# Key scaling between the steps of a matrix iteration, and layer-norm statistics per row block instead of in pairs

## The chip, the cores and the metric

The kernel runs on all 8 cores of one Trainium2 chip. Each core holds one of the 8 sequences of the batch (8192 rows of 1024 numbers) and runs the same program; no core exchanges data with another. The time is device microseconds of the slowest core.

## The reference

Three sublayers follow one another on `x`, each over a layer norm: half of a gated feed-forward layer, a delta-rule attention with an MLP, and the same feed-forward layer again.

```
x = x + 0.5 * ffn(layernorm(x))
x = x + attn(layernorm(x))          # attn has its own layer norms inside
x = x + 0.5 * ffn(layernorm(x))

def delta(x):                       # inside attn
    q, k, v = split(x @ gates_w + gates_b)
    lr = x @ lr_w + lr_b
    k = k / norm(k)
    A = tril(k k^T, -1) + I         # T x T
    u = solve_triangular(A, v)
    y = (q k^T) @ (lr * u)          # over all T
    return y @ out_w + out_b
def attn(x):
    x = x + delta(layernorm(x));  return x + relu(layernorm(x) @ w1 + b1) @ w2 + b2
def ffn(x):                         # x_prev is x moved by one row
    r = sigmoid((mu_r*x + (1-mu_r)*x_prev) @ W_r)
    return r * (square(relu((mu_k*x + (1-mu_k)*x_prev) @ W_k)) @ W_v)
```

## The kernel before

The work of a core is cut into 16 macro tiles of 512 rows, each of four blocks `j` of 128 rows. Three stages run one after the other, each over all 16 tiles, with a barrier over all engines between them: A0 is the first feed-forward layer (it writes `X1S` to HBM), A1 is the recurrence of the delta rule (it writes the queries `QTS` to HBM and keeps the states `S` and `G` in SBUF), and B makes the attention's output, the MLP and the second feed-forward layer.

The kernel is written with a small recorder of its own. `p.op(engine, fn, deps)` appends one instruction to an engine and returns a token (engine, count). Each engine executes its list in the order in which it was recorded, and a dependency becomes a wait on the other engine's semaphore. `emit_stream` (L88 to L123) has one more rule: before each instruction an engine also waits for its own semaphore, up to the last of its instructions that anybody waits for. So whatever is recorded earlier on an engine holds what is recorded later, also where the two have nothing to do with each other.

In A1 a tile goes through these steps. The rows are normalised and transposed (L959 to L593), `q` and `k` are projected (L991), and for each block the Gram matrix of `k` is scaled by the inverse norms (L1043 to L1117, the norms stay in `B_sb`). Then the inverse of the four 128x128 triangles is found by six Newton steps (the loop `it`, from L1127 on). One step is a ping-pong of TensorE and VectorE: four matmuls into `PW` (L1133), an addition on VectorE that makes `nb_Q`, which lies in `nb_A` (L1140), four matmuls into `PX` (L1150) and four into `PW` (L1162), and two copies that make `nb_M` (L1169) and `nb_MT` (L1173). After the six steps each block's keys are scaled: eight multiplications of `kT` by `B_sb` on VectorE (L1181), eight transposes into `PT` on TensorE (L583, in the helper `transpose8`) and eight copies to `khat` on VectorE (L593). Only then come the large products of the recurrence, `rec_vks` first (L1205: `v` of block 0 into `PA`), which begin with 16 matmuls that do not read `kT`. `khat` is read at the tile's end (L1327, L1357).

In B a tile starts with two loads, 2 MB of `x1i2` issued by SyncE and 1 MB of `qTin` issued by ScalarE's queue. `ln_stats_pair` (L640) then records the statistics of the layer norm of blocks 0 and 1, and again of 2 and 3: two sums on VectorE (L646), two squares with an accumulated sum on ScalarE (L651), small VectorE operations (L656 to L662), Ln and Exp on ScalarE (L667, L675) and a last small one on VectorE (L678). Behind them is the product `y` of the state `G_b` and `qTin`: eight chunks `jq` of eight matmuls (L1536), in turn into the PSUM banks `PW` and `PX`, each copied to `yT` by ScalarE (L1545), which frees the bank for the chunk after the next. Then, in two halves of two blocks: `norm_to` (L687) writes the normalised rows `a0b` on ScalarE (L689), 16 matmuls with `outw_s` (L1568) and two for the bias (L1575) make the output in `PA`, VectorE adds the two (L1580), and the sum's own layer norm follows in the single form `ln_stats` (sum L602, square L605, L610 to L616, Ln L621, Exp L628, L631) with its normalisation L1593, transposes and copies (L583, L593). The MLP (L1613, L1643) ends each half, with another layer norm and transposes (L699) into `ln3T`. The second feed-forward layer closes the tile: its mix on VectorE (L727 to L737) and its products (L769, L795, L816), with a sigmoid on ScalarE (L804).

The single form `ln_stats` makes its square wait for its sum (the last dependency of `t_sq`), which the pair form does not; otherwise the two have the same operations, the pair form with two numbers in each small one. The pair form has its own little tiles `stp`, the single form four slots of `stt`, by `j % 4`.

Of the kernel before, what the change touches and what calls it, by code (L numbers as in the profile page):

```python
# [181 lines left out]
def build(T=8192, dbg=False, stop_after=None, a1_parts=127, b_parts=255):  # L182
# [41 lines left out]
    with root:  # L224
# [412 lines left out]

        bstt_pair = [Buf(), Buf()]

        def ln_stats_pair(srcs, deps_l, pslot, second_ln=False):  # L640
            b0 = 16 * pslot
            bs = bstt_pair[pslot]
            n = len(srcs)
            t_red = []
            for i, (s_ap, dx) in enumerate(zip(srcs, deps_l)):
                t_red.append(p.op("vector", (lambda s_ap, i, b0: lambda e: e.reduce_sum(  # L646
                    stp[:, b0 + i:b0 + i + 1], s_ap, axis=AX.X))(s_ap, i, b0),
                    deps=dx + (bs.wdeps() if i == 0 else [])))
            t_sq = []
            for i, (s_ap, dx) in enumerate(zip(srcs, deps_l)):  # L650
                t_sq.append(p.op("scalar", (lambda s_ap, i, b0: lambda e: e.activation(  # L651
                    out=sqd[:, 0:C], in_=s_ap, func=AF.Square,
                    accum_out=stp[:, b0 + 2 + i:b0 + 3 + i]))(s_ap, i, b0),
                    deps=dx + bsqd[0].wdeps() + (bs.wdeps() if i == 0 else [])))
                bsqd[0].wc(t_sq[-1])
            t_mean = p.op("vector", (lambda b0, n: lambda e: e.tensor_scalar(  # L656
                out=stp[:, b0 + 4:b0 + 4 + n], in0=stp[:, b0:b0 + n], scalar1=1.0 / C,
                scalar2=None, op0=ALU.mult))(b0, n), deps=t_red)
            t_mm2 = p.op("vector", (lambda b0, n: lambda e: e.tensor_mul(
                stp[:, b0 + 6:b0 + 6 + n], stp[:, b0 + 4:b0 + 4 + n],  # L660
                stp[:, b0 + 4:b0 + 4 + n]))(b0, n), deps=[t_mean])
            t_var = p.op("vector", (lambda b0, n: lambda e: e.scalar_tensor_tensor(  # L662
                out=stp[:, b0 + 8:b0 + 8 + n], in0=stp[:, b0 + 2:b0 + 2 + n],
                scalar=1.0 / C, in1=stp[:, b0 + 6:b0 + 6 + n], op0=ALU.mult,
                op1=ALU.subtract))(b0, n), deps=[t_sq[-1], t_mm2])
            if not second_ln:
                t_ln = p.op("scalar", (lambda b0, n: lambda e: e.activation(  # L667
                    out=stp[:, b0 + 10:b0 + 10 + n], in_=stp[:, b0 + 8:b0 + 8 + n],
                    func=AF.Ln, bias=ccols[:, 0:1]))(b0, n), deps=[t_var, cc])
            else:  # L670
                t_ln = p.op("scalar", (lambda b0, n: lambda e: e.activation(
                    out=stp[:, b0 + 10:b0 + 10 + n], in_=stp[:, b0 + 8:b0 + 8 + n],
                    func=AF.Ln, scale=ccols[:, 4:5], bias=ccols[:, 5:6]))(b0, n),
                    deps=[t_var, cc])
            t_sc = p.op("scalar", (lambda b0, n: lambda e: e.activation(  # L675
                out=stp[:, b0 + 12:b0 + 12 + n], in_=stp[:, b0 + 10:b0 + 10 + n],
                func=AF.Exp, scale=ccols[:, 1:2]))(b0, n), deps=[t_ln])
            t_nb = p.op("vector", (lambda b0, n: lambda e: e.scalar_tensor_tensor(  # L678
                out=stp[:, b0 + 14:b0 + 14 + n], in0=stp[:, b0 + 4:b0 + 4 + n],
                scalar=-1.0, in1=stp[:, b0 + 12:b0 + 12 + n], op0=ALU.mult,  # L680
# [1076 lines left out]
```

How the kernel before makes its waits and increments, by code:

```python
        def emit_stream(eng_api, engine):  # L96
            max_w = defaultdict(int)
            crossing = sorted(waited[engine])
            ci = 0
            count = 0
            dcnt = defaultdict(int)
            dci = defaultdict(int)
            for o in streams[engine]:
                if not o.dma:
                    while ci < len(crossing) and crossing[ci] <= count:
                        v = crossing[ci]
                        if max_w[engine] < v < o.seq:
                            eng_api.wait_ge(sems[engine], v)
                            max_w[engine] = v
                        ci += 1
                else:
                    s = o.dma
                    cr = dcross[s]
                    while dci[s] < len(cr) and cr[dci[s]] <= dcnt[s]:
                        v = cr[dci[s]]
                        if max_w[s] < v:
                            eng_api.wait_ge(dma_sems[s], v)
                            max_w[s] = v
                        dci[s] += 1
                    dcnt[s] += 16
                for (s, v) in o.deps:
                    if v > max_w[s]:
                        eng_api.wait_ge(sems[s] if s in ENGINES else dma_sems[s], v)
                        max_w[s] = v
                inst = o.fn(eng_api)
                if o.dma:
                    inst.then_inc(dma_sems[o.dma], 16)
                else:
                    inst.then_inc(sems[engine], 1)
                    count += 1
```

## Time and profile before

| | us |
|---|---|
| median of the runs (2) | 10187.42 (10162.03 to 10212.81) |
| the profiled execution, its own time | 10152.04 |
| its span, slowest core (5) | 10150.3 |
| spans of all cores | 10122.0 to 10150.3 |
| TensorE busy with matmuls | 5447.8 (54%) |
| VectorE busy | 2899.3 (29%) |
| ScalarE busy | 2370.6 (23%) |

Time outside the span is 1.7 us, so the span is the time. No engine is busy for more than 54% of it, so the shares of busy time name no bound. The kernel is a chain that goes from engine to engine, and the question of each stage is which wait ends last in it. All of the trace below is of core 5, the slowest; PE is TensorE's matmuls, DVE VectorE, ACT ScalarE.

### The profile page before, as it was taken

To read this page: it belongs to the slowest core of one execution; us is meant where nothing else is said; L and a number is where in the kernel's file an instruction comes from. 1 tells how busy PE (TensorE), PEld (TensorE's weight loads), DVE (VectorE), ACT (ScalarE), POOL (GpSimd) and SP (SyncE) were. 2 spreads that over 40 slices of the span, in tenths; PEclk is the share of its full clock that TensorE was granted. 3 is DMA by queue.
4 is the path that set the end of the run, shared out by engine and by line. 5 is a ranking of instruction groups with operands and counts; after the bars stand their busy time and mean duration, and the time that the engine had idled before them with its cause. 6 is when DMAs were issued, how large, how long until landed. Compare 5 with 4: busy or idle time off the path is not lost.

```text
span 10150.3 us, 80747 instructions; the slowest of 8 cores (10122.0 to 10150.3 us)
## 1 busy us (share of the span) xinstructions
PE 5447.8 (54%) x24105; PEld 2266.0 (22%) x24105; DVE 2899.3 (29%) x7377; ACT 2370.6 (23%) x3735; POOL 0.2 (0%) x4
## 2 busy tenths in 40 slices
PE   2455545555555555555555533555555555555555
PEld 1122222222222222222222211222222222222222
DVE  0334344222222222222222202222222222222222
ACT  3232332211111111111111122222222222222222
POOL 0000000000000000000000000000000000000000
PEclk9877777777777777777777766777776777777777
DMA  3212212000000000000000021000000000000000
GB/s 106 74 60 70 67 59 67 32 13 13 13 13 13 13 13 13 13 13 13 13 13 13 9 73 39 21 21 21 21 21 21 21 21 23 21 21 23 22 22 23
DMA packets 101498, 294.85 MB, mean 29 GB/s; under 512 B 7631, under 2 KB 40655, under 8 KB 100057
## 3 DMA queue, kind: packets, MB, share of 16 engines
q1 hardware_dynamic: 55130, 201.60, 5.8%
q10 hardware_dynamic: 45952, 88.09, 2.8%
q8 instruction: 214, 3.51, 0.1%
q14 instruction: 202, 1.65, 0.1%
HBM read 205.77 MB, written 83.89 MB: 29 GB/s over the span
## 4 chain that ended last, share of the span: by engine, by line
PE 50%; DVE 21%; ACT 11%; issue 10%; DMA 6%; DVEq 1%; ACTq 0%; SPq 0%; PEldq 0%
PE PA L795 5%; PE PB L816 5%; PE PA L1568 3%; PE PT L583 3%; ACT sqd L605 3%; DVE stt L602 3%; PE PB L1643 3%; PE PW L991 3%; PE PW L769 3%; PE PX L991 2%; PE PX L769 2%; PE PB L1223 2%; PE PA L1223 2%; PE PW L1613 2%; DMA x1i<-X1S 2%
## 5 line engine op out<-in xcount | busy, mean ns | idle before, releaser
L583 PE MATMUL PT<-ident_b,a1nb 128*128 128x128 bf16 x1024 | 129.5, 306 | 971.4 <-ACT a1nb L699 524.9
L769 PE MATMUL PW<-xkT,wk_s 128*128 128x512 bf16 x512 | 171.4, 495 | 554.9 <-DVE xkT L737 310.5
L1536 PE MATMUL PW<-qTin,G_b 128*128 128x512 bf16 x512 | 171.6, 496 | 498.7 <-DMA qTin<-QTS 303.8
L605 ACT ACTIVATE sqd<-x1i 128x1024 bf16<-128x1024 f32 x128 | 135.2, 1056 | 1124.3 <-DVE stt L602 1071.8
L1295 DVE TENSOR_SCALAR wt<-ut,lr_c 128x512 bf16<-128x512 bf16 x64 | 22.6, 353 | 1169.8 <-ACT ut L1286 1169.8
L1568 PE MATMUL PA<-outw_s,yT 128*128 128x512 bf16 x1024 | 319.5, 481 | 24.0 <-ACT yT L1545 13.4
L583 PEld LDWEIGHTS PT<-ident_b,a1nb 128*128 128x128 bf16 x1024 | 99.1, 138 | 1031.1 <-issue 1031.1
L769 PE MATMUL PW<-a1nT,wk_s 128*128 128x512 bf16 x512 | 148.1, 441 | 322.3 <-DVE a1nT L737 310.0
L583 PE MATMUL PT<-ident_b,a0nb 128*128 128x128 bf16 x512 | 64.8, 307 | 470.7 <-ACT a0nb L966 470.7
L991 PE MATMUL PW<-a0nT,wg_s 128*128 128x512 bf16 x1024 | 268.3, 409 | 51.9 <-PE PX L991 29.4
L1643 PE MATMUL PB<-w_s,hT 128*128 128x512 bf16 x1024 | 269.5, 423 | 31.1 <-ACT hT L1623 22.9
L1655 DVE TENSOR_TENSOR a1b<-a1b,PB 128x1024 f32<-128x1024 f32 x64 | 78.2, 1221 | 706.0 <-PE PB L1650 706.0
L1683 DVE SCALAR_TENSOR_TENSOR a1b<-PB,hT 128x1024 f32<-128x1024 f32 x64 | 78.4, 1225 | 682.4 <-PE PB L816 682.4
L848 DVE SCALAR_TENSOR_TENSOR x1b<-PB,r_sb 128x1024 f32<-128x1024 f32 x64 | 78.4, 1225 | 641.2 <-PE PB L816 635.7
L991 PE MATMUL PX<-a0nT,wg_s 128*128 128x512 bf16 x1024 | 243.2, 380 | 31.6 <-PE PW L991 29.2
L1580 DVE TENSOR_TENSOR a1b<-a0b,PA 128x1024 f32<-128x1024 f32 x64 | 78.2, 1222 | 580.5 <-PE PA L1575 580.5
L816 PE MATMUL PB<-wv_s,qTin 128*128 128x512 bf16 x1024 | 234.2, 382 | 16.6 <-PE PA L795 16.6
L795 PE MATMUL PA<-wr_s,yT 128*128 128x512 bf16 x1024 | 234.2, 382 | 14.9 <-PE PB L816 12.5
L816 PE MATMUL PB<-wv_s,kactT 128*128 128x512 bf16 x1024 | 231.2, 379 | 16.6 <-PE PA L795 16.6
L795 PE MATMUL PA<-wr_s,xrT 128*128 128x512 bf16 x1024 | 231.2, 379 | 14.8 <-PE PB L816 12.5
L1267 ACT ACTIVATE b_sb<-PA 128x512 bf16<-128x512 f32 x32 | 19.1, 597 | 920.8 <-PE PA L1223 907.5
L1223 PE MATMUL PB<-S_b,kT 128*128 128x512 bf16 x512 | 193.0, 377 | 71.5
(244 smaller groups left out, 9519.9 us busy)
## 6 DMA issues: line engine op xcount, KB each, us to landing
x0b<-X SPq DMA_DIRECT2D x64, 512.0 KB, 3.8
x0add<-X SPq DMA_DIRECT2D x64, 512.0 KB, 4.5
X1S<-x1b SPq DMA_DIRECT2D x64, 512.0 KB, 2.9
x1i<-X1S SPq DMA_DIRECT2D x64, 512.0 KB, 3.4
x1i<-X1S SPq DMA_DIRECT2D x16, 2048.0 KB, 9.6
OUT<-a0b SPq DMA_DIRECT2D x64, 512.0 KB, 2.7
QTS<-khat ACTq DMA_DIRECT2D x16, 1024.0 KB, 4.5
qTin<-QTS ACTq DMA_DIRECT2D x16, 1024.0 KB, 5.8
```

The lines of the kernel that those rows point to most:

```text
L583: trs.append(p.op("tensor", (lambda k: lambda e: e.transpose(PT[:, 128 * k:128 * (k + 1)], src_fn(k), ident_b[:, :]))(k), deps=deps))
L602: t_sum = p.op("vector", (lambda src_ap, s0: lambda e: e.reduce_sum(stt[:, s0:s0 + 1], src_ap, axis=AX.X))(src_ap, s0), deps=deps_x + bs.w ...
L605: t_sq = p.op("scalar", (lambda src_ap, s0: lambda e: e.activation(out=sqd[:, 0:C], in_=src_ap, func=AF.Square, accum_out=stt[:, s0 + 1:s0 ...
L769: mms.append(p.op("tensor", (lambda bank, dk, ck: lambda e: e.matmul(bank[:, :], wk_t[:, C * ck + 128 * dk:C * ck + 128 * (dk + 1)], xkT_t ...
L795: rmms.append(p.op("tensor", (lambda j, h, ck: lambda e: e.matmul(PA[:, 512 * h:512 * (h + 1)], xrT_t[:, 512 * ck + 128 * j:512 * ck + 128 ...
L816: vmms.append(p.op("tensor", (lambda j, h, dk: lambda e: e.matmul(PB[:, 512 * h:512 * (h + 1)], kactT_t[:, 512 * dk + 128 * j:512 * dk + 1 ...
L991: mms.append(p.op("tensor", (lambda bank, dk, ck, off: lambda e: e.matmul(bank[:, :], wg_s[:, 3 * C * ck + off + 128 * dk:3 * C * ck + off ...
L1223: mms.append(p.op("tensor", (lambda bank, j, h, ik, is_stop: lambda e: e.matmul(bank[:, 512 * h:512 * (h + 1)], kT[:, 512 * ik + 128 * j:5 ...
L1536: mms.append(p.op("tensor", (lambda bank, jq, ik: lambda e: e.matmul(bank[:, :], G_b[:, C * ik + 128 * jq:C * ik + 128 * (jq + 1)], qTin[: ...
L1568: mms.append(p.op("tensor", (lambda j, h, jv: lambda e: e.matmul(PA[:, 512 * h:512 * (h + 1)], yT[:, 512 * jv + 128 * j:512 * jv + 128 * ( ...
L1613: mms.append(p.op("tensor", (lambda bank, dk, ck, half: lambda e: e.matmul(bank[:, 0:256], w1_s[:, C * ck + 128 * dk:C * ck + 128 * (dk + 1)],
L1643: mms.append(p.op("tensor", (lambda j, h, dk: lambda e: e.matmul(PB[:, 512 * h:512 * (h + 1)], hT[:, 512 * dk + 128 * j:512 * dk + 128 * ( ...
```

## The change

Two things are moved. In A1 the scaling, transposing and copying of one block's keys becomes the function `do_kscale`, which is called at the end of each of the first four Newton steps instead of four times after the sixth. In B the paired statistics before the product `y` go; each block's statistics are made in the single form within the loop over the blocks, ahead of its normalisation. The instructions of both parts stay as they were but for this form. The small tile `stp` goes with the two helpers. All line numbers behind L248 move by 1 to 60.

```diff
-        def ln_stats_pair(srcs, deps_l, pslot, second_ln=False):
...
-        def norm_to(src_ap, deps_x, sc_ap, nb_ap, out_ap, bout, stoks, pslot):
...
+            def do_kscale(j):
+                last_sc = None
+                for ik in range(NCT):
+                    deps = [bkT.w, bB_sb.w] + (bkT.rs[-1:] if bkT.rs else [])
+                    last_sc = p.op("vector", (lambda j, ik: lambda e: e.tensor_mul(
...
+                transpose8(
...
+                    [last_sc], bkhat)
+                bkT.rc(bkhat.w)
             for it in range(6 if a1_parts & 1 else 0):
...
                 bnMT.wc(t_MT)
-            for j in range(4 if a1_parts & 1 else 0):
-                last_sc = None
...
+                if (a1_parts & 1) and it < 4:
+                    do_kscale(it)
...
             bqT.wc(t_qi)
-            st_a0 = {}
-            for pj in range(2):
-                js = (2 * pj, 2 * pj + 1)
-                stoksA, outsA = ln_stats_pair(
-                    [x1i2[:, C * js[0]:C * (js[0] + 1)], x1i2[:, C * js[1]:C * (js[1] + 1)]],
-                    [[bx1i2.w], [bx1i2.w]], pj)
...
               for j in (2 * half, 2 * half + 1):
                 asl = j % 2
-                stoksA, sc_ap, nb_ap, pjA = st_a0[j]
-                t_a0 = norm_to(x1i2[:, C * j:C * (j + 1)], [bx1i2.w], sc_ap, nb_ap,
-                               a0b[:, C * asl:C * (asl + 1)], ba0[asl], stoksA, pjA)
+                stoks, sc_ap, nb_ap = ln_stats(x1i2[:, C * j:C * (j + 1)], [bx1i2.w],
+                                               j % 4)
+                t_a0 = p.op("scalar", (lambda j, asl, sc_ap, nb_ap: lambda e: e.activation(
+                    out=a0b[:, C * asl:C * (asl + 1)], in_=x1i2[:, C * j:C * (j + 1)],
+                    func=AF.Identity, scale=sc_ap, bias=nb_ap))(j, asl, sc_ap, nb_ap),
+                    deps=stoks + [bx1i2.w] + ba0[asl].wdeps())
```

On TensorE in A1, from the sixth Newton step on, the order before is this (`PT<-ident_b,kT` are the transposes of the keys, 32 for the four blocks, and the last row is the first product of the recurrence):

```order
L1133 MATMUL PW<-nb_M,nb_AT 128x128 x4
L1150 MATMUL PX<-nb_A,nb_MT 128x128 x4
L1162 MATMUL PW<-nb_MT,nb_A 128x128 x4
L583 MATMUL PT<-ident_b,kT 128x128 x32
L1205 MATMUL PA<-wg_s,a0nT 128x512 x16
```

In the changed kernel the same place, from the fourth step on (the lines are 1 to 60 lower: L1089, L1106 and L1118 are the three products of a step, L582 the transposes, L1148 the recurrence):

```order
L1089 MATMUL PW<-nb_M,nb_AT 128x128 x4
L1106 MATMUL PX<-nb_A,nb_MT 128x128 x4
L1118 MATMUL PW<-nb_MT,nb_A 128x128 x4
L582 MATMUL PT<-ident_b,kT 128x128 x8
L1089 MATMUL PW<-nb_M,nb_AT 128x128 x4
L1106 MATMUL PX<-nb_A,nb_MT 128x128 x4
L1118 MATMUL PW<-nb_MT,nb_A 128x128 x4
L1089 MATMUL PW<-nb_M,nb_AT 128x128 x4
L1106 MATMUL PX<-nb_A,nb_MT 128x128 x4
L1118 MATMUL PW<-nb_MT,nb_A 128x128 x4
L1148 MATMUL PA<-wg_s,a0nT 128x512 x16
```

Eight transposes now stand behind each of the first four steps, and the recurrence follows the sixth step directly. VectorE's list moves in the same way: eight multiplications and eight copies behind each of the first four `nb_MT`.

On ScalarE in B, from the load of `qTin` at a tile's start, the order before is this (`sqd,stp<-x1i` are the squares, `stp<-stp,ccols` Ln and Exp, `yT` the copies of the product):

```order
L1515 DMA qTin<-QTS 128x8x512
L651 ACTIVATE sqd,stp<-x1i 128x1024 x2
L667 ACTIVATE stp<-stp,ccols 128x2
L675 ACTIVATE stp<-stp,ccols 128x2
L651 ACTIVATE sqd,stp<-x1i 128x1024 x2
L667 ACTIVATE stp<-stp,ccols 128x2
L675 ACTIVATE stp<-stp,ccols 128x2
L1545 ACTIVATE yT<-PW 128x512
```

The same place in the changed kernel (L1480 are the copies to `yT`, L604, L620 and L627 the square, Ln and Exp of the single form):

```order
L1458 DMA qTin<-QTS 128x8x512
L1480 ACTIVATE yT<-PW 128x512
L1480 ACTIVATE yT<-PX 128x512
L1480 ACTIVATE yT<-PW 128x512
L1480 ACTIVATE yT<-PX 128x512
L1480 ACTIVATE yT<-PW 128x512
L1480 ACTIVATE yT<-PX 128x512
L1480 ACTIVATE yT<-PW 128x512
L1480 ACTIVATE yT<-PX 128x512
L604 ACTIVATE sqd,stt<-x1i 128x1024
L620 ACTIVATE stt<-stt,ccols 128x1
L627 ACTIVATE stt<-stt,ccols 128x1
```

The eight copies of `y` now stand first, and block 0's statistics behind them.

On VectorE in B, between block 0 and block 1, the order before is this (`a1nT<-PT` are the copies of block 0's transposes, L1580 the addition that makes block 1's `a1b`):

```order
L616 TENSOR_SCALAR stt<-stt 128x1
L631 TENSOR_SCALAR stt<-stt 128x1
L593 COPY a1nT<-PT 128x128 x8
L1580 TENSOR_TENSOR a1b<-a0b,PA 128x1024
L602 TENSOR_REDUCE stt<-a1b 128x1
```

The same place in the changed kernel (L592 are the copies, L1520 the addition):

```order
L592 COPY a1nT<-PT 128x128 x8
L601 TENSOR_REDUCE stt<-x1i 128x1
L609 TENSOR_SCALAR stt<-stt 128x1
L612 TENSOR_TENSOR stt<-stt 128x1
L615 TENSOR_SCALAR stt<-stt 128x1
L630 TENSOR_SCALAR stt<-stt 128x1
L1520 TENSOR_TENSOR a1b<-a0b,PA 128x1024
```

Block 1's sum and its four small operations now stand between the copies and the addition.

## Rows read from the trace of the kernel before

**Rows 1.** Line L1536 in B: what its engine sat idle for (us, times).
```profile
  ACT yT L1545: 186.7, 16
```
**Rows 2.** Timeline, PE, B tile m = 7: start, us, engine line operation, [idle before <-releaser].
```profile
7900.90 3.57 PE L1536 MATMUL PW<-qTin,G_b 128*128 128x512 bf16 x8 [5.90 <-DMA qTin<-QTS]
7904.62 2.10 PE L1536 MATMUL PX<-qTin,G_b 128*128 128x512 bf16 x8
7918.34 3.57 PE L1536 MATMUL PW<-qTin,G_b 128*128 128x512 bf16 x8 [11.62 <-ACT yT L1545]
...
7930.74 1.89 PE L1536 MATMUL PX<-qTin,G_b 128*128 128x512 bf16 x8 [0.26 <-PE PW L1536]
7933.46 3.61 PE L1568 MATMUL PA<-outw_s,yT 128*128 128x512 bf16 x16 [0.84 <-ACT yT L1545]
```
**Rows 3.** Timeline, ACT, the same tile.
```profile
7907.41 1.06 ACT L651 ACTIVATE sqd<-x1i 128x1024 bf16<-128x1024 f32 x1 [15.11 <-DMA x1i<-X1S]
...
7910.91 1.28 ACT L667 ACT_TABLE_LOAD   x1 [1.12 <-DVE stp L662]
7912.21 0.30 ACT L667 ACTIVATE stp<-stp,ccols 128x2 f32<-128x2 f32 x1
...
7917.60 0.60 ACT L1545 ACTIVATE yT<-PW 128x512 bf16<-128x512 f32 x1
...
7932.72 0.60 ACT L1545 ACTIVATE yT<-PX 128x512 bf16<-128x512 f32 x1 [1.54 <-PE PX L1536]
7933.47 1.24 ACT L689 ACTIVATE a0b<-x1i,stp 128x1024 f32<-128x1024 f32 x1
```
**Rows 4.** Timeline, DVE and ACT, the same tile, from block 0's addition to block 1's.
```profile
7937.99 1.22 DVE L1580 TENSOR_TENSOR a1b<-a0b,PA 128x1024 f32<-128x1024 f32 x1 [20.27 <-PE PA L1575]
7939.31 1.22 DVE L602 TENSOR_REDUCE stt<-a1b 128x1 f32<-128x1024 f32 x1
7940.62 1.06 ACT L605 ACTIVATE sqd<-a1b 128x1024 bf16<-128x1024 f32 x1 [5.92 <-DVE stt L602]
...
7943.28 1.24 ACT L1593 ACTIVATE a1nb<-a1b,stt 128x1024 bf16<-128x1024 f32 x1 [0.41 <-DVE stt L631]
...
7945.79 1.14 DVE L593 COPY a1nT<-PT 128x128 bf16<-128x128 bf16 x8 [2.60 <-PE PT L583]
...
7952.19 1.22 DVE L1580 TENSOR_TENSOR a1b<-a0b,PA 128x1024 f32<-128x1024 f32 x1 [5.26 <-PE PA L1575]
```
**Rows 5.** Timeline, PE and DVE, A1 tile m = 8: a Newton step, the sixth, the key scaling.
```profile
4002.88 0.69 DVE L1173 CAST nb_MT<-PW 128x512 bf16<-128x512 f32 x1 [0.17 <-DVE nb_M L1169]
...
4004.41 0.69 DVE L1140 TENSOR_TENSOR nb_A<-PW,twoi 128x512 bf16<-128x512 f32 x1 [0.84 <-PE PW L1133]
...
4017.75 0.59 PE L1162 MATMUL PW<-nb_MT,nb_A 128*128 128x128 bf16 x4
4018.57 0.69 DVE L1173 CAST nb_MT<-PW 128x512 bf16<-128x512 f32 x1 [0.17 <-DVE nb_M L1169]
4019.36 1.71 DVE L1181 TENSOR_TENSOR kT<-kT,B_sb 128x128 bf16<-128x128 bf16 x8
4021.21 1.01 PE L583 MATMUL PT<-ident_b,kT 128*128 128x128 bf16 x8 [2.88 <-DVE kT L1181]
4022.40 1.14 DVE L593 COPY khat<-PT 128x128 bf16<-128x128 bf16 x8 [1.33 <-PE PT L583]
4023.65 1.71 DVE L1181 TENSOR_TENSOR kT<-kT,B_sb 128x128 bf16<-128x128 bf16 x8
...
4035.10 4.93 PE L1205 MATMUL PA<-wg_s,a0nT 128*128 128x512 bf16 x16
```
**Rows 6.** Line L667 in B: the table loads (ns min/median/max, first and last start).
```profile
L667 ACT ACT_TABLE_LOAD  x15: 1283/1283/1283, 6402.6 to 9911.7; - x15
```
**Rows 7.** Windows of core 5: us, busy (x) of PE, PEld, DVE, ACT, POOL, granted clock, DMA, GB/s.
```profile
8098.00:8144.00 46.00, 42.50 (x184) 16.99 (x182) 7.35 (x6) 14.82 (x21) 0.00 (x0) 0.98 0.10 35
4019.00:4035.00 16.00, 4.05 (x32) 3.10 (x32) 10.52 (x57) 0.00 (x0) 0.00 (x0) 0.50 0.00 1
```

More of the change, by code:

```diff
@@ L636, in ln_stats @@
             return [t_sc, t_nb], stt[:, s0 + 6:s0 + 7], stt[:, s0 + 7:s0 + 8]
-        bstt_pair = [Buf(), Buf()]
-        def ln_stats_pair(srcs, deps_l, pslot, second_ln=False):
[L641 to L680, printed above, removed]
-                op1=ALU.mult))(b0, n), deps=[t_sc, t_mean])
-            bs.wc(t_nb)
-            outs = [(stp[:, b0 + 12 + i:b0 + 13 + i], stp[:, b0 + 14 + i:b0 + 15 + i])
-                    for i in range(n)]
-            return [t_sc, t_nb], outs
@@ L687, in norm_to @@
-        def norm_to(src_ap, deps_x, sc_ap, nb_ap, out_ap, bout, stoks, pslot):
-            t_n = p.op("scalar", (lambda src_ap, sc_ap, nb_ap, out_ap: lambda e:
-                       e.activation(out=out_ap, in_=src_ap, func=AF.Identity,
-                                    scale=sc_ap, bias=nb_ap))(src_ap, sc_ap, nb_ap, out_ap),
-                       deps=list(stoks) + list(deps_x) + bout.wdeps())
-            bout.wc(t_n)
-            bstt_pair[pslot].rc(t_n)
-            return t_n
         def stats_norm(src_ap, deps_x, j, lnb_t, blnb_t, sl, second_ln=False):
@@ L1176, in build @@
                 bnMT.wc(t_MT)
-            for j in range(4 if a1_parts & 1 else 0):
-                last_sc = None
-                for ik in range(NCT):
-                    deps = [bkT.w, bB_sb.w] + (bkT.rs[-1:] if bkT.rs else [])
-                    last_sc = p.op("vector", (lambda j, ik: lambda e: e.tensor_mul(
-                        kT[:, 512 * ik + 128 * j:512 * ik + 128 * (j + 1)],
-                        kT[:, 512 * ik + 128 * j:512 * ik + 128 * (j + 1)],
-                        B_sb[:, 128 * j:128 * (j + 1)]))(j, ik), deps=deps)
-                bkT.wc(last_sc)
-                bB_sb.rc(last_sc)
-                transpose8(
-                    (lambda j: lambda ik: kT[:, 512 * ik + 128 * j:512 * ik + 128 * (j + 1)])(j),
-                    (lambda j: lambda ik: khat[:, C * j + 128 * ik:C * j + 128 * (ik + 1)])(j),
-                    [last_sc], bkhat)
-                bkT.rc(bkhat.w)
+                if (a1_parts & 1) and it < 4:
+                    do_kscale(it)
             inc_ks = bool(a1_parts & 8)
@@ L1519, in build @@
             bqT.wc(t_qi)
-            st_a0 = {}
-            for pj in range(2):
-                js = (2 * pj, 2 * pj + 1)
-                stoksA, outsA = ln_stats_pair(
-                    [x1i2[:, C * js[0]:C * (js[0] + 1)], x1i2[:, C * js[1]:C * (js[1] + 1)]],
-                    [[bx1i2.w], [bx1i2.w]], pj)
-                for i, j in enumerate(js):
-                    st_a0[j] = (stoksA, outsA[i][0], outsA[i][1], pj)
             y_last = None
@@ L1557, in build @@
                 asl = j % 2
[L1558 to L1560 removed]
+                stoks, sc_ap, nb_ap = ln_stats(x1i2[:, C * j:C * (j + 1)], [bx1i2.w],
[4 more added lines that the diff above has]
+                    deps=stoks + [bx1i2.w] + ba0[asl].wdeps())
+                ba0[asl].wc(t_a0)
+                bstt[j % 4].rc(t_a0)
                 bx1i2.rc(t_a0)
```

8 lines of the change are left out of this document (7 added, 1 removed).

## Prediction

> **What bounds the kernel now.** The table of busy time comes first, and it names no engine: the busiest, TensorE, has 54%. So I read who waits for whom, stage by stage, and looked at the two places that the change touches. In B the waits of line L1536, the product `y`, show 186.7 us in 16 pauses that end with ScalarE's copy L1545 [rows 1]. The timeline of one tile tells why. TensorE makes the first two chunks, finds both banks full and stands still for 11.62 us [rows 2]. ScalarE could have emptied them within a microsecond, but its list has the paired statistics first. They wait for the 2 MB of `x1i2` until 7907.41, then run square, table load, Ln and Exp twice over, and the first copy to `yT` starts only at 7917.60 [rows 3]. This is a wait by order, not by data. And when TensorE resumes, its eight matmuls take 3.57 us where a steady chunk takes 1.89 [rows 2]: after the pause it runs at the lower of its two levels.
>
> In A1 the timeline shows a chain without overlap. One block's scaling is eight multiplications, eight transposes and eight copies, and the next block's multiplications wait behind the copies on VectorE. From the last product of the sixth step (4017.75) to the first of the recurrence (4035.10) lie 17.35 us [rows 5], in which TensorE is busy for 4.05 of 16 us, at a granted clock of 0.50, the 1.2 GHz level [rows 7].
>
> **B: what goes.** The copies of `y` now follow the load of `qTin` directly. The pause shrinks to the gap between steady chunks, 0.26 us [rows 2]: 186.7 - 16 x 0.26 = 182.5 us. The restart at the lower level goes too, as TensorE now runs on from its second chunk, which with 2.10 us is nearly at the upper one [rows 2]: 16 x (3.57 - 1.89) = 26.9 us. Together 209.4 us. Nothing else is late for these chunks: `qTin` is there, both banks alternate, and a copy takes 0.60 of 2.15 us.
>
> **B: what comes instead.** The statistics of each block are now made just ahead of its normalisation, and the addition L1580 waits for it. The nearest row is the layer norm of `a1b`, the same single form: from its square to the end of its normalisation 7943.28 + 1.24 - 7940.62 = 3.90 us, and its sum starts 1.31 us ahead of the square [rows 4].
>
> For block 0 the sum is early, since VectorE is idle. Its square stands behind the last copy to `yT` and starts 0.75 us after that copy does (7932.72 to 7933.47 [rows 3]). The chain has the table load in it, which comes after a wait and takes 1.30 us until Ln starts [rows 3]. So the normalisation ends 0.75 + 3.90 + 1.30 = 5.95 us after the last copy starts, and the addition can start some 0.09 us later, the hop from the sum's end to the square (7940.62 - 7939.31 - 1.22 [rows 4]). Before it started 7937.99 - 7932.72 = 5.27 us after it. Block 0 is late by 0.77 us, times 16: 12 us.
>
> For blocks 1 to 3 the sum stands behind eight copies on VectorE. From the start of such copies to the next VectorE operation it takes 1.25 us (4022.40 to 4023.65 [rows 5]), so the addition can start 1.25 + 1.31 + 3.90 + 0.09 = 6.55 us after the copies start. Before it started 7952.19 - 7945.79 = 6.40 us after them, bound by the matmuls, with VectorE idle for 5.26 of it [rows 4]. So the chain fits into that gap but for 0.15 us; as other blocks can lie a little to either side, I take 0.2 for each of three, 16 x 0.6 = 10 us. The matmuls L1568 are the cover. With all cover gone each block would pay the whole 1.31 + 3.90 = 5.21 us; with a perfect one nothing. I take the value near nothing, because the gap is measured and the order puts the chain into it. Behind ScalarE's waits for this chain stands only the layer norm that needs its result, so nobody else is held. Part B is 209.4 - 12 - 10 = 187 us.
>
> A rule of the Trainium skill speaks against the first of these terms. The row shows a table load of 1.28 us with Ln 1.30 us behind its start, once in 15 tiles [rows 3, 6]. The Trainium skill, "ScalarE: Activation LUTs", section "What ACT_TABLE_LOAD costs", gives the load the same 1.283 us but adds a drain of some 1.38 us, 2.66 us for each switch of sets. By that block 0 would be late by 1.36 us more, 20 us in 15 tiles, and the whole sum 20 us smaller. The trace does not show the drain behind the load, so the sum goes by the row.
>
> **A1.** All instructions stay; four groups move between the steps. What goes is the stretch of 17.35 us, but for the product's own 0.59 and a gap of 0.26 between dependent products (the value from rows 2): 16.5 us. What comes is a longer way from one step to the next, four times. Today the next `nb_Q` starts 4004.41 - 4002.88 = 1.53 us after `nb_MT` [rows 5]. With a group between them it is 0.79 to the first multiplication (4018.57 to 4019.36), 1.85 to the transposes, 1.19 to the copies and 1.25 to the next VectorE operation, together 5.08 [rows 5]. That is 3.55 more each, 14.2 for four. The gain is 2.3 us a tile, 37 us for 16 tiles. It is so small because both lists keep their order: TensorE's next products stand behind the transposes, which wait for VectorE, and VectorE's `nb_Q` stands behind the copies. New is only that four matmuls (0.59 and their gap of 0.26) lie beside eight copies, 1.25 us, and that the sixth step's own copies lie beside the recurrence. If that cover fails, each step pays the 0.84 us for which VectorE waits today [rows 5]: 3.4 a tile, which makes the gain a loss of 1.1, or 17 us in all. So the bounds are -17 and, with the smallest gap that rows show in place of 0.26 (0.10, from 4018.57 + 0.69 to 4019.36), +39 us. I take 37, as 0.85 is well below 1.25.
>
> **The sum.** 187 + 37 = 224 us. Against the profiled execution that is 10152 - 224 = 9928 us. The median of the two runs lies 35 us above that execution, and from there it would be 9963. I predict 9935, nearer to the execution from which the rows are. That is 2.2% of 10152; 2%, about what a measurement of this kernel can tell from no change, is 203 us.
>
> **The rivals.**
>
> First, the interleaving in A1 gives nothing: TensorE's matmuls and VectorE's copies turn out to be serial, as each list also waits for its own earlier work. For it speaks how closely each group follows the last today; against it the 1.25 us of copies against 0.85. The time is 10152 - 187 + 17 = 9982 at worst, 9965 with no gain at all.
>
> Second, the new chains in B are longer than the one measured by about a microsecond each, a wait in place of the one removed: 4 x 16 x 1 = 64 us less gain, 9992. For it speaks that 6.55 and 6.40 are so close that any growth shows in full; against it that all its steps are measured in the same stage.
>
> Third, the other side. The chains of blocks 1 to 3 have no cover at all, because each would start only when the block's products are done. Place: the addition L1580. Price: 3 x 5.21 + 0.77 = 16.4 us a tile against 209.4/16 + 2.3 = 15.4 won, 1.0 us a tile or 16 us slower, 10168. It decides from the point at which more than 94% of the chain is uncovered. Against it speak the order, where the sum stands ahead of the addition, and the 5.26 us in which VectorE is idle [rows 4].
>
> Fourth, the clock does not come up for the longer dense stretch in B. Its six later chunks and block 0's 16 matmuls (two chunks) would cost 8 x 1.68 = 13.4 us a tile more than I count, 215 us, and the time would be 10143. Against it: the clock rises today in the second chunk [rows 2] and stays at 0.98 for 46 us, 42.50 of them busy [rows 7].
> The Trainium skill, "TensorE: Matmul & The Clock Gate", section "Seeing it yourself", says that three cores of a die with dense matmuls bring the die to 13/16 of its clock. By that a chunk would take 1.89 x 16/13 = 2.33 us (an estimate from that page), the eight chunks 3.5 us more, 56 us in all. The 46 us at 0.98, in a program that all eight cores run, do not agree.
>
> **How the numbers follow.** I give my forecast 0.70, no gain in A1 0.14, longer chains 0.09, uncovered chains 0.03, the clock 0.04. The forecast's own range is 9900 to 9965: without any lateness in B (22 us) it is 9906 from the profiled execution, and from the median of the runs 9963. The first and second rival, seen from that median, reach to 10017 and 10027. A range from 9890 to 10005 leaves out the third and fourth and the far end of the first two. Faster by over 2% needs more than 203 us; the forecast has 21 to spare, and misses it with about one chance in ten, so 0.63. The rest of it, the first two rivals and the clock are within 2%: 0.34. Slower by over 2% is 0.03, should the third and fourth come together.
>
> **What would show it.** The pause before the third chunk of `y` should fall from 11.6 to about 0.3 us and that chunk take 1.9 us. Block 0's addition should start about 6.0 us after the last copy to `yT`, the other blocks' 6.4 to 6.8 us after their copies. In A1 `nb_Q` should start 5.1 us after `nb_MT` in the steps behind a group, and the recurrence 0.9 us after the last product of the sixth step. The table load should stay at one a tile. I am wrong if TensorE waits for `a0b` in B for more than 2 us a tile, or if a Newton step with a group is longer by more than 4.4 us.

## The result and the profile after

The changed kernel takes 10023.4 us in the median of 11 runs (9920.37 to 10124.09), the kernel before on the same chip 10193.93 us (10 runs, 10149.55 to 10296.71). The ratio is 0.9792, with a 95% interval of 0.9736 to 0.9848: faster, and whether by more than 2% the interval leaves open. In many executions of both kernels one die worked at a lower granted clock, which lengthens both medians (the median after lies 18 us above the predicted range) and the two profiled executions far less. Those compare more directly: 10152.04 before and 9929.37 after, 222.7 us less, where the working gave 224 and 9928. From the lowest run to the lowest it is 229.2 less. The slowest core is now core 2 (span 9927.5); the other cores lie between 9862.1 and 9917.3.

In B the waits of the product's line (L1471 now) no longer name ScalarE. Columns: us, times; core 2.

```profile
  DMA qTin<-QTS: 327.7, 16
  PE PW L1471: 12.3, 48
  PE PX L1471: 12.2, 48
```

The 186.7 us of [rows 1] are gone, and a gap of 12.3/48 = 0.26 us per chunk stands in their place. What remains is the start of the tile, which waits for `qTin`. One tile on TensorE, core 2 (start, us, engine, line, operation, idle before it):

```profile
7779.84 3.35 PE L1471 MATMUL PW<-qTin,G_b 128*128 128x512 bf16 x8 [7.08 <-DMA qTin<-QTS]
7783.34 1.89 PE L1471 MATMUL PX<-qTin,G_b 128*128 128x512 bf16 x8
7785.48 1.89 PE L1471 MATMUL PW<-qTin,G_b 128*128 128x512 bf16 x8 [0.26 <-PE PX L1471]
...
7796.19 1.89 PE L1471 MATMUL PX<-qTin,G_b 128*128 128x512 bf16 x8 [0.26 <-PE PW L1471]
7798.92 3.61 PE L1508 MATMUL PA<-outw_s,yT 128*128 128x512 bf16 x16 [0.84 <-ACT yT L1480]
```

Set against [rows 2], which are of core 5: the third chunk follows after 0.26 us instead of 11.62 and takes 1.89 us instead of 3.57. Both the pause and the restart at the lower level have gone; on core 5 it is the same, with 1.89 us for the third chunk in all 16 tiles. What has come is on ScalarE and VectorE, same tile of core 2:

```profile
7798.18 0.60 ACT L1480 ACTIVATE yT<-PX 128x512 bf16<-128x512 f32 x1 [1.54 <-PE PX L1471]
7798.98 1.06 ACT L604 ACTIVATE sqd<-x1i 128x1024 bf16<-128x1024 f32 x1 [0.20 <-ACT yT L1480]
...
7800.52 1.28 ACT L620 ACT_TABLE_LOAD   x1 [0.40 <-DVE stt L615]
7801.82 0.29 ACT L620 ACTIVATE stt<-stt,ccols 128x1 f32<-128x1 f32 x1
...
7802.97 1.24 ACT L1495 ACTIVATE a0b<-x1i,stt 128x1024 f32<-128x1024 f32 x1 [0.47 <-DVE stt L630]
```
```profile
7800.23 0.21 DVE L615 TENSOR_SCALAR stt<-stt 128x1 f32<-128x1 f32 x1 [12.40 <-ACT sqd L604]
...
7804.31 1.22 DVE L1520 TENSOR_TENSOR a1b<-a0b,PA 128x1024 f32<-128x1024 f32 x1 [1.49 <-ACT a0b L1495]
...
7812.11 1.32 DVE L592 COPY a1nT<-PT 128x128 bf16<-128x128 bf16 x8 [2.60 <-PE PT L582]
...
7819.09 1.22 DVE L1520 TENSOR_TENSOR a1b<-a0b,PA 128x1024 f32<-128x1024 f32 x1 [1.70 <-PE PA L1515]
```

Block 0's addition starts 7804.31 - 7798.18 = 6.13 us after the last copy to `yT`, where [rows 3, 4] gave 5.27, and it now waits for the normalised rows. Block 1's, 6.98 us after its copies began, still waits for its matmuls. The addition's line over the whole stage says the same. First before (L1580), then after (L1520), both of core 5:

```profile
  PE PA L1575: 580.5, 64
```
```profile
  ACT a0b L1495: 69.2, 47
  PE PA L1515: 30.1, 17
```

VectorE stood idle for 580.5 us behind matmuls, ahead of all 64 additions; the statistics of the blocks now lie in that time. 47 additions wait for ScalarE's chain, 69.2 us in all, and 17 still for matmuls. So the cover is all but used up.

In A1 the timeline of VectorE and TensorE shows one step with a group behind it and the end of the sixth (core 2, tile m = 8):

```profile
3965.49 0.69 DVE L1129 CAST nb_MT<-PW 128x512 bf16<-128x512 f32 x1 [0.17 <-DVE nb_M L1125]
3966.28 1.71 DVE L1072 TENSOR_TENSOR kT<-kT,B_sb 128x128 bf16<-128x128 bf16 x8
3969.32 1.14 DVE L592 COPY khat<-PT 128x128 bf16<-128x128 bf16 x8 [1.33 <-PE PT L582]
3970.64 0.69 DVE L1096 TENSOR_TENSOR nb_A<-PW,twoi 128x512 bf16<-128x512 f32 x1 [0.17 <-DVE khat L592]
```
```profile
3968.14 1.01 PE L582 MATMUL PT<-ident_b,kT 128*128 128x128 bf16 x8 [2.88 <-DVE kT L1072]
3969.30 0.58 PE L1089 MATMUL PW<-nb_M,nb_AT 128*128 128x128 bf16 x4
...
3998.55 0.58 PE L1118 MATMUL PW<-nb_MT,nb_A 128*128 128x128 bf16 x4
3999.28 6.07 PE L1148 MATMUL PA<-wg_s,a0nT 128*128 128x512 bf16 x16
```

The next `nb_Q` starts 5.15 us after `nb_MT` (1.53 in [rows 5]), and it waits for nothing but the copies ahead of it: the four matmuls of 0.58 us beside them are hidden. The recurrence starts 0.73 us after the sixth step's last product, 17.35 before.

For all that follows one table holds the means over 15 tiles of each run's trace, in us, of one core each: core 5, but core 4 of the run with the statistics alone and core 2 of the paired form behind `y`, where A1, which these two leave as it was, takes what it took before. "Steps" runs from the first Newton product to the first of the recurrence, "blocks" from there to the last block's product with its triangle's inverse (L1222 after), "y" from the product's first matmul to the first with `outw_s`, "block 0" from there to its addition, "block 1" from that addition to the next. "A1 tile" and "B tile" run from one tile's start to the next one's.

| kernel | A1 steps | A1 blocks | A1 tile | B y | B block 0 | B block 1 | B tile |
|---|---|---|---|---|---|---|---|
| before | 39.29 | 76.05 | 255.96 | 32.49 | 4.58 | 14.12 | 249.85 |
| after | 36.91 | 75.22 | 252.39 | 19.83 | 5.33 | 14.46 | 238.23 |
| e1_scale_only | 36.89 | 75.33 | 252.58 | 32.33 | 4.53 | 14.25 | 249.58 |
| e2_stats_only | 39.29 | 76.05 | 255.96 | 19.47 | 5.33 | 14.56 | 237.69 |
| e3_pair_behind_y | 39.28 | 76.07 | 255.97 | 19.72 | 10.71 | 14.31 | 243.51 |
| e4_norm_twice | 36.89 | 75.35 | 252.59 | 19.57 | 6.68 | 15.79 | 242.93 |
| e5_stats_in_y | 36.91 | 75.20 | 252.36 | 20.08 | 4.53 | 14.20 | 237.33 |
| e6_scale_in_gaps | 26.97 | 74.99 | 242.30 | 19.73 | 5.35 | 14.52 | 238.29 |
| e7_last_reader | 36.91 | 56.75 | 234.47 | 19.69 | 5.33 | 14.56 | 238.13 |
| e8_all | 26.98 | 56.57 | 224.64 | 20.18 | 4.55 | 13.92 | 236.56 |

### The profile page after: what moved, and what is told of

It is laid out like the page before. It is cut to its first block, busy times and chain, and to the rows that moved or that the text cites. A ratio compares the mean times of both kernels' runs of the same rounds, so it can differ in the third digit from the quotient of the medians.

```text
span 9927.5 us, 81243 instructions; the slowest of 8 cores (9862.1 to 9927.5 us)
## 1 busy us (share of the span) xinstructions
PE 5408.0 (54%) x24105; PEld 2257.4 (23%) x24105; DVE 2926.2 (29%) x7505; ACT 2389.4 (24%) x3799; POOL 0.2 (0%) x4
## 4 chain that ended last, share of the span: by engine, by line
PE 50%; DVE 21%; ACT 12%; issue 10%; DMA 6%; DVEq 1%; ACTq 0%; SPq 0%; PEldq 0%
PE PA L736 5%; PE PB L757 5%; ACT sqd L604 3%; PE PT L582 3%; DVE stt L601 3%; PE PB L1583 3%; PE PW L932 3%; PE PW L710 3%; PE PX L932 2%; PE PX L710 2%; PE PA L1166 2%; PE PB L1166 2%; PE PW L1553 2%; PE PA L1148 2%; PE PA L1508 2%
## 5 line engine op out<-in xcount | busy, mean ns | idle before, releaser
L582 PE MATMUL PT<-ident_b,a1nb 128*128 128x128 bf16 x1024 | 129.5, 306 | 992.8 <-ACT a1nb L640 524.1
L604 ACT ACTIVATE sqd<-x1i 128x1024 bf16<-128x1024 f32 x192 | 202.8, 1056 | 1315.2 <-DVE stt L601 1285.2
L582 PEld LDWEIGHTS PT<-ident_b,a1nb 128*128 128x128 bf16 x1024 | 99.1, 137 | 1052.2 <-issue 1052.2
L1471 PE MATMUL PW<-qTin,G_b 128*128 128x512 bf16 x512 | 146.1, 437 | 339.9 <-DMA qTin<-QTS 327.7
L582 PE MATMUL PT<-ident_b,a0nb 128*128 128x128 bf16 x512 | 64.7, 305 | 470.6 <-ACT a0nb L907 470.6
L601 DVE TENSOR_REDUCE stt<-x1i 128x1 f32<-128x1024 f32 x192 | 234.3, 1220 | 203.2 <-DMA x1i<-X1S 180.4
L1166 PE MATMUL PA<-S_b,kT 128*128 128x512 bf16 x512 | 193.0, 377 | 71.5
```

Of the source, the lines that this page charges most:

```text
L582: trs.append(p.op("tensor", (lambda k: lambda e: e.transpose(PT[:, 128 * k:128 * (k + 1)], src_fn(k), ident_b[:, :]))(k), deps=deps))
L601: t_sum = p.op("vector", (lambda src_ap, s0: lambda e: e.reduce_sum(stt[:, s0:s0 + 1], src_ap, axis=AX.X))(src_ap, s0), deps=deps_x + bs.w ...
L604: t_sq = p.op("scalar", (lambda src_ap, s0: lambda e: e.activation(out=sqd[:, 0:C], in_=src_ap, func=AF.Square, accum_out=stt[:, s0 + 1:s0 ...
L1166: mms.append(p.op("tensor", (lambda bank, j, h, ik, is_stop: lambda e: e.matmul(bank[:, 512 * h:512 * (h + 1)], kT[:, 512 * ik + 128 * j:5 ...
```

## The experiments

**Each part alone.** The two edits lie in different stages, so each was made by itself on the kernel before. The first takes only the scaling's move:

```diff
             for it in range(6 if a1_parts & 1 else 0):
...
+                if (a1_parts & 1) and it < 4:
+                    do_kscale(it)
-            for j in range(4 if a1_parts & 1 else 0):
...
```

> The change in A1 alone, B as before. By the theory that only four matmuls beside eight copies and the sixth step's own copies are won, the steps' stretch is 2.4 us a tile shorter, 38 us in all, plus up to 13 us that the recurrence itself was shorter in the changed kernel: a span of 10100 to 10112 us on an undisturbed chip, against 10150. nb_Q starts 5.1 us after nb_MT behind a group, and the recurrence 0.7 us after the last product of the sixth step, before 17.4. By the rival, that the two lists are serial and nothing is won, the span stays at 10150 or rises by up to 17 us.

The four runs took 10167.55 to 10280.03 us, with a median of 10229.4 against 10254.9 for the kernel before in the same round: the times alone decide nothing, the trace does. In the profiled run the span of core 5 went from 10150.3 to 10084.3, 16 us below what was expected. The steps are shorter by 39.29 - 36.89 = 2.40 us a tile, and the A1 tile by 3.38, or 54 us in 16 tiles. The steps do what was worked out. A further 0.98 us comes from elsewhere in the tile, although no instruction there has changed.

The second takes only the statistics:

```diff
-            for pj in range(2):
...
-                stoksA, outsA = ln_stats_pair(
...
-                stoksA, sc_ap, nb_ap, pjA = st_a0[j]
+                stoks, sc_ap, nb_ap = ln_stats(x1i2[:, C * j:C * (j + 1)], [bx1i2.w],
+                                               j % 4)
```

> The change in B alone, A1 as before. By the theory of the order in ScalarE's list the pause of 11.6 us before the third chunk of y goes in all tiles and the chunk takes 1.9 us: 210 us less, some 28 us given back by later additions, a span near 9970 us. If the two parts of the change helped or hindered each other, e1 and e2 together would not make up the 223 us of the changed kernel; by the theory they do within 15 us.

The median is 10082.14 us (6 runs, lowest 10022.58), the ratio 0.9846 with an interval of 0.9752 to 0.9939: faster, by 2% or not is open. No run came down to the expected 9970; single cores did, with 9917.4 to 9944.5 us where the granted clock was 0.772 or more. The B tile is shorter by 12.16 us, 195 us in 16; A1 is as before to the hundredth. By tiles the two parts give 54 + 195 = 249 us against 16 x (3.57 + 11.62) = 243 for both together. By spans it fits less well: cores that keep a clock of 0.77 or more are shorter by some 60 us with the first part and some 200 with the second, against 239 for the mean of all cores with both, so there the sum misses by about 20 us, more than the 15 that were expected. The parts add up in the tiles; what else is in the spans was not taken apart.

**Order or form?** The second edit changes two things at once: the statistics move behind `y`, and the pairs become single blocks. So the paired form was kept and only recorded behind the product, with the keys scaled as before:

```diff
+            byT.wc(y_last)
+            st_a0 = {}
+            for pj in range(2):
+                js = (2 * pj, 2 * pj + 1)
+                stoksA, outsA = ln_stats_pair(
```

> The kernel before with one thing moved: the paired statistics are recorded behind the eight chunks of y, in their old form. By the theory of order the pause goes as it does in the changed kernel (210 us), but block 0's normalisation now stands behind both pairs, 10.0 us of work from the first square to the last Exp: its addition starts some 12.1 us after the last copy to yT, before 5.3, which gives back 110 us. Span near 10050 us. By the rival, that the form is what matters and the single form is the cheaper one, the pause stays or the span stays above 10130; by another, that only the order matters and the form not at all, the span is as in e2, near 9970.

The two runs took 10179.66 and 10031.85 us, the ratio is 0.9869 (0.9729 to 1.0009), so the times alone don't show a gain; the trace does. The product takes 19.72 us, so the pause goes by the order alone. Block 0's addition, though, is 10.71 us behind the first matmul with `outw_s`, 6.1 more than before: 98 us in 16 tiles, where 110 were expected. ScalarE's list, core 2, shows why:

```profile
7921.33 0.60 ACT L1537 ACTIVATE yT<-PX 128x512 bf16<-128x512 f32 x1 [1.54 <-PE PX L1528]
7922.07 1.06 ACT L651 ACTIVATE sqd<-x1i 128x1024 bf16<-128x1024 f32 x1
...
7924.81 1.28 ACT L667 ACT_TABLE_LOAD   x1 [0.34 <-DVE stp L662]
...
7926.88 1.06 ACT L651 ACTIVATE sqd<-x1i 128x1024 bf16<-128x1024 f32 x1
...
7931.49 1.24 ACT L689 ACTIVATE a0b<-x1i,stp 128x1024 f32<-128x1024 f32 x1
```

Block 0's normalisation stands behind the statistics of all four blocks and starts 10.16 us after the last copy; in the changed kernel it was 4.79. The B tile gains 6.34 us instead of 11.62 (5.4 to 6.5 when cores 2, 4 and 5 are each set against themselves). The order removes the pause. How little is given back is decided by the second half of the change, which makes each block's statistics just ahead of its normalisation; pairs recorded ahead of each half were not tried, so it isn't shown that the single form as such matters.

**Is the chain what the additions wait for?** If the chain sum, square, Ln, Exp, normalisation ends last in all blocks, one more operation in it shows in full, four times a tile; if the matmuls cover it, only block 0 pays. So `a0b` was normalised twice:

```diff
+                t_a0 = p.op("scalar", (lambda j, asl, sc_ap, nb_ap: lambda e: e.activation(
...
+                    deps=[t_a0])
```

> The changed kernel with block's normalisation a0b done twice, 1.24 us and a hop more in each of the four chains. By the theory that after the change the chain of each block is what its addition waits for, and the cover by the matmuls is used up, block 0 is later by 1.3 us and the others by 1.0 to 1.2, 4.6 a tile: 73 us more than the changed kernel, 9998 us. By the rival, that the matmuls still cover the chains of blocks 1 to 3 with room to spare, only block 0 pays: 21 us more, 9946.

The median is 10125.35 us (9 runs, lowest 9972.63), the ratio to the kernel before 0.9761 (0.9714 to 0.9808). Lowest to lowest it is 52 us above the changed kernel, less than the 73 expected, but not all of that is of stage B: on core 5, whose span grew by 58.7 us, the stages ahead were 16 us shorter in this execution. Stage B, from the first `y` to the start of the last product, has 3876.65 us against 3801.5 on core 5, so 75 more, close to the 73 of the theory and far from the 21 of its rival. Block 0 is later by 1.35 us and block 1 by 1.33. The waits of the addition, core 5:

```profile
  ACT a0b L1499: 179.5, 64
```

All 64 additions now wait for the chain, none for a matmul. So the changed kernel has next to no room left in its cover (block 3, with 1.0 us, pays least). How much of the chain the matmuls cover there this run can't tell, as an uncovered chain would show the added operation in full too; that is read from the additions themselves, below.

**Can the chain's cost be had back?** The sums need only `x1i2`, and ScalarE idles for 1.54 us between two copies to `yT`. So the four sums were put at the tile's start, one square behind each of the copies of chunks 2 to 5, and one Ln and one Exp for all four blocks:

```diff
+            t_mean4, t_mm24 = st4_sums(st4_w, x1i2, [bx1i2.w])
...
+                if 2 <= jq <= 5:
+                    t_sq4 = st4_square(jq - 2, st4_w, x1i2, [bx1i2.w])
+                if jq == 5:
+                    stoks4 = st4_finish(t_sq4, t_mean4, t_mm24)
```

> The changed kernel, with the statistics of all four blocks made while y runs: sums on VectorE at the tile's start, one square on ScalarE behind each of the copies 2 to 5 of y, and one Ln and one Exp for the four together behind copy 5. By the theory that the four chains cost 1.7 us a tile on the path (0.8 at block 0, 0.3 at block 1, 0.6 at block 3) and that ScalarE has room for a square in the 1.5 us between two copies, y keeps its 19.8 us and the additions come back to where they were in the kernel before: 27 us less than the changed kernel in stage B, a span near 9898 us on an undisturbed chip. By the rival, that ScalarE's list is again the bound as soon as anything stands between the copies of y, y becomes longer by the squares that it waits for, 1 to 5 us a tile, and the span is 9920 to 9980.

The runs took 9869.99, 10004.12 and 10126.45 us. The waits of the addition on core 5 (span 9868.0, 43.6 less than in the changed kernel):

```profile
  PE PA L1561: 351.3, 64
```

Every addition waits for its matmuls again; block 0 is back at 4.53 us, and `y` pays 0.25 us for the squares in between. But the B tile gains only 0.9 us, the stage 14 us where 27 were expected. The four blocks get back 1.83 us of a tile (0.80 in block 0, 0.26 in block 1, 0.77 in the other half) and the MLP behind them 0.29, but `y` (0.25), the second feed-forward layer (46.11 to 46.72) and the way to the next tile (0.36) take 1.22 of it away again. The matmuls of that layer are the same; over its 47 us the granted clock is 0.954 on the mean of 15 tiles in the changed kernel and 0.939 here. Why it shifted was not tried. The rest of core 5's shorter span, 30 us, lies ahead of the stage touched: A1 begins 19 us earlier in this execution, and 10 us more lie between there and B, though the A1 tile is as long as before. So the 9869.99 us, which are below the expected 9898, are no sign that the theory's 27 us were won.

**Is A1's gain small because of the order of the lists?** The prediction held that interleaving gives so little because a whole group stands in each step's way. VectorE waits 0.84 us twice in a step. So the groups were cut up: four multiplications behind each step's copies, the transposes behind the third product, the eight copies in the wait behind `nb_Q`.

```diff
+            ks_a = [lambda: ks_mul(0, 0), lambda: ks_mul(1, 0), lambda: ks_cp(0),
+                    lambda: ks_cp(1), lambda: ks_mul(3, 0), lambda: ks_cp(2)]
+            ks_b = [lambda: ks_mul(0, 1), lambda: ks_mul(1, 1), lambda: ks_mul(2, 0),
+                    lambda: ks_mul(2, 1), lambda: ks_mul(3, 1), None]
+            ks_t = [None, 0, 1, None, 2, 3]
...
+                ks_a[it]()
...
-                if (a1_parts & 1) and it < 4:
-                    do_kscale(it)
+                if ks_b[it] is not None:
+                    ks_b[it]()
```

> The changed kernel, with the key scaling cut into pieces of four multiplications or eight copies on VectorE, each recorded where VectorE waits for TensorE in a step (0.83 us behind nb_Q, 0.84 us behind nb_MT), and the transposes behind the third product of a step. By the theory that the interleaving of the change won little only because whole groups stand in the lists in one piece, the six steps shrink from 36.9 to 26 to 28 us, 150 to 170 us in all: near 9765 us. By the rival, that the semaphore waits between more pieces cost as much as they hide, the steps stay above 34 us.

The runs took 9741.46, 9895.61 and 10115.65 us, the lowest 24 us below what was expected. The steps fall from 36.91 to 26.97 us. One step on VectorE, core 5:

```profile
3889.74 0.69 DVE L1120 TENSOR_TENSOR nb_A<-PW,twoi 128x512 bf16<-128x512 f32 x1 [0.21 <-PE PW L1113]
3890.61 1.14 DVE L1095 COPY khat<-PT 128x128 bf16<-128x128 bf16 x8 [0.17 <-DVE nb_A L1120]
3891.92 0.69 DVE L1152 CAST nb_M<-PX 128x512 bf16<-128x512 f32 x1 [0.17 <-PE PW L1143]
3892.78 0.69 DVE L1156 CAST nb_MT<-PW 128x512 bf16<-128x512 f32 x1 [0.17 <-PE PT L1084]
3893.58 0.90 DVE L1075 TENSOR_TENSOR kT<-kT,B_sb 128x128 bf16<-128x128 bf16 x4
3894.39 0.68 DVE L1120 TENSOR_TENSOR nb_A<-PW,twoi 128x512 bf16<-128x512 f32 x1
```

In this step VectorE no longer waits for more than 0.21 us: the copies fill what was the wait for the second and third product, the multiplications that for the next step's first. From `nb_MT` to `nb_Q` it is 1.61 us, where a whole group made it 5.15.

**A wait that nobody needs.** In the blocks of the recurrence a matmul with `S_b` took 0.52 us and one of like size elsewhere 0.23. Each of the 64 of a tile is noted as a reader of its piece of `S_b`, so the later write of `S_b` waits for each, and by the recorder's rule TensorE waits for each before its next instruction. TensorE goes through its list in order, so it is enough to note the last one of each piece, eight of the 64:

```diff
-                            bSb_t[ik].rc(mms[-1])
+                            bSb_t[ik].rs = [mms[-1]]
```

> The changed kernel, with one line changed in the recurrence: of the matmuls that read a block of S_b only the last is kept as its reader. By the theory that each of these matmuls (L1166) takes 0.52 us because each is waited for by somebody, so that TensorE waits for each before it issues the next, all but the last eight of a tile come down to 0.23 us: 112 x 0.29 = 33 us less of 62 a tile at most, and as only half of block 3's still wait, some 15 us a block less 4.5 x 3.5 = 16 us a tile, 250 us in all: near 9675 us. By the rival, that the reads of S_b or the weights kT set the 0.52 us, nothing changes.

The runs took 9609.13, 9694.67 and 9891.22 us, ratio to the kernel before 0.9493 (0.9383 to 0.9604). On core 5 the span is 9607.3 us, 304 less than in the changed kernel, where some 250 were expected. One block, first of the changed kernel, then of this one, both of core 5:

```profile
4013.48 8.27 PE L1166 MATMUL PA<-S_b,kT 128*128 128x512 bf16 x16
```
```profile
3860.09 3.63 PE L1166 MATMUL PA<-S_b,kT 128*128 128x512 bf16 x16
```

Per matmul it was 0.517 and is 0.227 us, at a granted clock of 1.00, the 2.4 GHz level, in both stretches (4013.40 to 4021.80 and 3860.00 to 3864.00); the reads and the weights are the same too, so the rival is out. The page's group of this line, in the same order (busy us, mean ns, idle before):

```profile
L1166 PE MATMUL PB<-S_b,kT 128*128 128x512 bf16 x512 | 193.0, 377 | 71.5
```
```profile
L1166 PE MATMUL PB<-S_b,kT 128*128 128x512 bf16 x512 | 134.0, 379 | 16.7
```

The mean of 377 ns hardly moves and hides it. About half of the gain is in the idle time, which names no releaser, and half in the busy time, as the matmuls overlap more. In both banks together the matmuls with `S_b` fall from 35.0 to 18.6 us a tile, 16.4 less, about 56 x 0.29: the eight that are still noted keep their wait, and block 3 takes 5.80 us instead of 3.63. (The expectation's 16 us a tile is that; the 112 matmuls and 62 us in its working are wrong, as a tile has 64.) The blocks as a whole fall by 18.5 us; 1.9 of the rest is in the matmuls of L1148, which are the same as before and were busy for 309.5 us on core 5 and are for 278.8. It is the largest single gain found, and no wait in the profile named it.

**All three together.**

```diff
+                if 2 <= jq <= 5:
+                    t_sq4 = st4_square(jq - 2, st4_w, x1i2, [bx1i2.w])
...
+                ks_a[it]()
...
+                            bSb_t[ik].rs = [mms[-1]]
```

> The three of e5, e6 and e7 together. By the theory that they lie in different places of the chain their gains add up: 27 + 160 + 250 us, near 9490 us.

The median is 9524.59 us of 4 runs, the lowest 9415.5; the kernel before on the same chip has 10263.19 (7 runs) and 10144.72. Lowest to lowest it is 0.928. The A1 tile is at 224.64 us, 27.8 less than in the changed kernel, where the two edits in A1 took off 10.1 and 17.9 by themselves; the B tile is at 236.56. So the edits add up in the tiles, as they lie in different places. With its lowest run 74 us below the 9490 expected it beats both kernels.

## Why the prediction was right, and where a term was off

**The pause (predicted -209.4 us).** On core 5, from which the rows are, the 16 tiles took 520.3 us from the first matmul of `y` to the first with `outw_s` and take 317.8, 202.5 less; the mean of all eight cores is 207.7 less. Pause and restart at the lower level, which were priced from [rows 2], are both gone in the tile shown. What is missing on core 5 lies in the second chunk, which was taken to stay as it is: it took 2.04 us on the mean and takes 2.45. The clock now comes up later in it: the granted clock was 0.89 over the second chunk of [rows 2] and is 0.66 over that of the same tile after (7773.60 to 7776.35).

**Block 0 (predicted 0.77 us late).** Measured 0.76 on the mean of 16 tiles of core 5, 5.32 to 6.08; in the tiles with a table load in the chain it is 6.13 after, and was 5.27 before in all but one. The rule that was weighed, the Trainium skill's "ScalarE: Activation LUTs", section "What ACT_TABLE_LOAD costs", would have made it 2.1. The trace does not agree: the load starts 0.08 us after the operation it waits for has ended (7800.52 - 7800.23 - 0.21), and Ln starts 1.30 us after the load. Both numbers are the same in all 15 tiles that have a load.

**Blocks 1 to 3 (predicted 0.6 us together).** On core 5 the addition comes later after the copies by 0.30 us in block 1 and 0.59 in block 3 and earlier by 0.20 in block 2, 0.69 together: 11 us, where 10 were predicted. On core 2 it is 0.68, 0.05 and 0.39, 1.12 together or 18 us. Where the chain ends last, the addition comes 6.56 to 6.62 us after the copies, close to the 6.55 that were worked out. Where it comes later, it mostly waits for its matmuls, as block 1 does for L1515 in the tile shown of core 2, and block 3 in 11 of 16 tiles of core 5. The size was right, but the blocks are not alike, as the prediction took them to be.

**A1 (predicted 2.3 us a tile, 37 us).** The steps gain 2.38 us a tile, 38 us. `nb_Q` starts 5.08 to 5.15 us after `nb_MT` (5.1 predicted), the recurrence 0.73 us after the last product (0.9). But the stage is shorter by 56 us. Of the other 18, 14 lie in matmuls of the same number and order: those of L1205 were busy for 319.3 us on core 5 and are, as L1148, for 309.5; the last product's (L1357, now L1300) went from 264.5 to 259.9. Much the same shift comes with the first edit alone. Over the blocks of the recurrence the granted clock was 0.913 on the mean and is 0.924 (0.921 with the first edit alone). So the rest of the tile spends more of its time at the upper level; why it came out to this side was not tried, and the prediction had no term for it.

**The sum.** On core 5 the span fell by 238.7 us: 185.7 in B (187 predicted), 55.7 in A1 (37), and the stage ahead of both took 2.8 more. The slowest core of the profiled execution after is another one, core 2, at a granted clock of 0.773 where core 5 has 0.775, and that hides 16 us. So the agreement of 222.7 with 224 is partly luck: A1's unforeseen 19 us are set off by the slower core.

B's agreement is partly luck too. Its terms as measured on core 5 make 202.5 - 12.2 - 11.0 = 179 us. And two B tiles of core 5 before, m = 5 and 6, took 255.9 and 255.6 us where the median is 249.3: the granted clock was at neither of its two levels there but at 0.81, for 104.2 us in all, which no core has in the profiled execution after. From tile m = 6, a chunk of `y`, and the window around it (columns as in [rows 2] and [rows 7]):

```profile
7671.84 2.26 PE L1536 MATMUL PX<-qTin,G_b 128*128 128x512 bf16 x8 [0.26 <-PE PW L1536]
7667.00:7686.00 19.00, 16.15 (x58) 5.56 (x56) 0.66 (x1) 4.48 (x7) 0.00 (x0) 0.81 0.00 0
```

By their excess over the median some 13 of B's 185.7 us are these two tiles. Cores 0 to 3 had no such stretch in either execution: there B fell by 171 us on the mean (158.6 to 179.3), A1 by 52, the span by 223. In the run with the scaling alone, whose B is that of the kernel before, cores 4 to 7 had none either, and against it their B fell by 184. So without the 0.81 B gained 171 to 184 us and A1 more than 50: the mechanisms and the total were right, while B was taken somewhat too large and A1 too small, and the two misses partly cancel.

**The rivals.** No gain in A1 is out by the steps, which gain 2.38 us a tile, and longer chains by the terms above. Uncovered chains are out by the additions, which are late by 0.69 us in the three blocks together and not by 15.6, and by the 17 of 64 that still wait for matmuls. The clock came up in the second chunk and stayed: all later chunks take 1.89 us. The 2.33 us by the rule of the Trainium skill's "TensorE: Matmul & The Clock Gate", section "Seeing it yourself", do not occur in that tile. Elsewhere in this case they nearly do, so the prediction dismissed that rule too widely when it went by one stretch of 46 us: with 2.26 us at 0.81, five chunks of the tile above come close to it, while the profiled execution after has no such stretch on any core.

**The sign of being wrong.** The prediction named a wait of TensorE for `a0b`, which can't show, as no matmul reads `a0b`. Its place is one step on: TensorE's transposes waited 446.5 us for `a1nb` on core 5 and wait 481.5, 2.2 us a tile more. That is over the 2 us that were named, though the additions are late by about what was forecast: part of it is matmuls that are done earlier, those with `outw_s` being busy for 308.1 us instead of 319.5.

## What to carry to other kernels

When an engine's list is executed in order, look for work that waits for a later load and stands ahead of work that could run at once; moving it costs only what its new chain adds, and that can be read from the slack of the instruction which consumes it. Moving a whole group into a ping-pong of two engines wins little; cut into pieces that fit its waits, the same work gained four times as much here (9.94 us a tile on top of 2.38). And look for instructions that are paced without any named wait, as with a list of readers in which only the last one counts.
